# A fused residual block on one core: Lora products between the groups of x, masks and code fill by GpSimd, merges between mask and codes

**Profile.** How to read it: one execution, slowest core, us unless ns; L and a number is a source line. 1 busy time by engine, 2 the same in 40 slices (tenths; PEclk the granted TensorE clock), 3 DMA queues, 4 the chain that set the end, 5 groups by cost and what they waited for, 6 DMA issues and landing times.

```text
span 142.8 us, 2080 instructions
## 1 busy us (share of the span) xinstructions
PE 123.2 (86%) x705; PEld 105.0 (74%) x705; DVE 110.7 (78%) x250; ACT 62.5 (44%) x112; POOL 28.9 (20%) x39
## 2 busy tenths in 40 slices
PE   0396498969993999689999799999999999999991
PEld 0374485649982998689999688888888887888890
DVE  5899999919999999999757999869555555573351
ACT  0387995647503543639996700071111111111131
POOL 7400000005403644619833600000000000000000
PEclk9999959986997799999999999999999999999999
DMA  1899993198990597282700000000112111133313
GB/s 16 264 271 324 310 388 93 45 325 291 271 330 12 148 212 234 69 248 94 246 3 0 0 0 5 0 0 0 73 73 78 73 73 73 73 147 147 147 73 149
DMA packets 14379, 19.22 MB, mean 135 GB/s; under 512 B 5410, under 2 KB 5474, under 8 KB 14370
## 3 DMA queue, kind: packets, MB, share of 16 engines
q1 hardware_dynamic: 13024, 18.75, 40.2%
q0 software_dynamic: 80, 0.26, 0.8%
q10 hardware_dynamic: 1266, 0.09, 0.6%
HBM read 14.56 MB, written 4.54 MB: 134 GB/s over the span
## 4 chain that ended last, share of the span: by engine, by line
PE 53%; DVE 32%; DMA 7%; issue 3%; ACT 1%; SPq 1%; DVEq 0%
PE psC L1001 10%; PE psC L1004 10%; PE psC L1009 10%; PE psC L989 9%; DVE quant L775 6%; DVE msk L772 3%; DMA hank<-kpad 3%; DVE xT L750 3%; DVE pm L490 2%; DMA cb<-in_condB_codebook_dram 2%; DVE quant L802 2%; DVE nrm L708 2%; DMA kpad<-ksb 2%; PE psX L1025 1%; PE psX L1023 1%
## 5 line engine op out<-in xcount | busy, mean ns | idle before, releaser
L989 PE MATMUL psC<-xT,toep 128*128 128x256 f32 (+1 forms) x248 | 41.9, 330 | 5.9 <-DVE xT L750 4.7
L989 PEld LDWEIGHTS psC<-xT,toep 128*128 128x128 f32 x248 | 39.1, 203 | 8.7 <-DVE xT L750 5.3
L870 DVE SCALAR_TENSOR_TENSOR y_lo<-psC,gate,y_hi 128x512 fp32r<-128x512 f32 (+1 forms) x16 | 11.5, 716 | 18.3 <-ACT y_hi L471 18.3
L471 ACT ACTIVATE y_hi<-psC,gate 128x512 fp32r<-128x512 f32 (+1 forms) x16 | 10.3, 662 | 31.9 <-PE psC L1009 12.1
L1001 PE MATMUL psC<-mt_hi,x_hi 128*128 128x512 f32 (+1 forms) x64 | 21.8, 383 | 0.7 <-ACT x_hi L422 0.7
L1004 PE MATMUL psC<-mt_lo,x_hi 128*128 128x512 f32 (+1 forms) x64 | 21.9, 382 | 0.0
L908 PE MATMUL psC<-ident,xrows 128*128 128x128 f32 x64 | 12.1, 354 | 7.2 <-DMA xrows<-in_x_dram 7.2
L415 ACT CAST x_hi<-xT 128x512 fp32r<-128x512 f32 x15 | 9.2, 618 | 17.1 <-DVE xT L750 17.1
L450 ACT COPY toep<-hank 128x1024 f32<-128x1024 f32 x15 | 15.6, 1042 | 2.1 <-DMA hank<-kpad 1.2
L1009 PE MATMUL psC<-mt_hi,x_lo 128*128 128x512 f32 (+1 forms) x64 | 16.2, 380 | 0.0
L908 PEld LDWEIGHTS psC<-ident,xrows 128*128 128x128 f32 x64 | 9.7, 182 | 8.5 <-issue 5.9
(11 more groups left out here) (217 smaller groups left out, 169.5 us busy)
## 6 DMA issues: line engine op xcount, KB each, us to landing
hank<-kpad SPq DMA_DIRECT2D x15, 512.0 KB, 4.3
xrows<-in_x_dram SPq DMA_DIRECT2D x16, 256.0 KB, 7.1
out_dram<-osb SPq DMA_DIRECT2D x8, 256.0 KB, 2.1
out_dram<-quant SPq DMA_DIRECT2D x8, 256.0 KB, 2.0
w_in<-in_L_cond_weight_dram SPq DMA_DIRECT2D x1, 1024.0 KB, 9.3
hank<-kpad SPq DMA_DIRECT2D x2, 256.0 KB, 4.0
wsel_dram<-wsel SPq DMA_DIRECT2D x1, 256.0 KB, 5.5
wrows<-wsel_dram SPq DMA_DIRECT2D x4, 64.0 KB, 4.0
```

The lines of the kernel that those rows point to most:

```text
L471: a.activation(y_hi[:, g % 4, part], y_bank(g, step)[:, part], ACT.Copy, scale=gate[:, g:g + 1]).then_inc(S["y_hi_sb"], 1)
L870: v.scalar_tensor_tensor(y_lo[:, g % 4, part], y_bank(g, step)[:, part], gate[:, g:g + 1], y_hi[:, g % 4, part].bitcast(F32), ALU.mult, AL ...
L989: last = m.matmul(conv_bank(i, j)[:, o:o + n], toep[:, i % NSLOT, j, d * P:(d + 1) * P], xh[:, 0:n // GB, :], start=(d == 0), stop=(d == N ...
```

**Old kernel.**

| | before |
|---|---|
| median of three runs | 145.28 us (145.08 to 145.74) |
| profiled execution | 145.96 us, span 142.8 us |
| PE, DVE, ACT, POOL busy | 86%, 78%, 44%, 20% of the span |
| first impulse response, store to `kpad` | 24.09 us, lands after 2.40 us |
| first `hank` rows | issued near 26.9 us, landed after 4.15 us |
| convolution of the sixteen pairs | 31.11 to 80.1 us |
| first product with the weight | 80.78 us |

**Computes.**

```python
# 1: convolution of every channel with a kernel K built from parameters, plus u*D, masked by a length
K = 2 * einsum('hn,hnl->hl', Ct, exp(P)).real
x = x + (causal_conv(x, K) + x * D[:, None]) * (arange(L) < length0)
# 2: masked mean over L, a 5-tap convolution over channels, a sigmoid gate
x = x + x * sigmoid(conv1d(masked_mean(x, length1), conv_w))[:, :, None]
# 3: a 512 x 512 weight with a Lora delta, quantised by a codebook of 64 entries
lora_delta = lora_B @ lora_A * 0.5
thresholds = (cb[:-1] + cb[1:]) * 0.5
quantized = cb[searchsorted(thresholds, (weight + lora_delta) / scale)]
x = x + x @ (quantized * scale + lora_delta).T
# 4: a 32 x 32 matrix chosen per batch element, over channels
x = x + einsum('bct,bcd->bdt', x, weights[condition])
```

**Modification.** The loads of `lora_B` and `lora_A` go from the place behind the tenth group of `x` to ScalarE's queue. TensorE transposes `lora_B` after group 4 and does the four delta products between groups 8 and 13; ScalarE copies them to `dlt` between its copies of groups 8 to 13, and the first `kernels_out` stands behind group 15. GpSimd fills `quant` with the lowest code, converts the lengths and makes both masks; its gather of the chosen matrices waits for the last group of `x`. VectorE normalises two parts of the weight before it adds the delta to the others, and the rest behind the slots. Its merges stand between mask and codes, and the masked copies and mean products stand behind the effective weight.

```diff
-MERGES = (2, 2, 2)
-PARTS = (0, 1, 2)
@@ sync
             for g in range(NG):
                 sp.dma_start(xrows[:, g, :], x_rows[g]).then_inc(in_x[g], 16)
-                if g == 9:
-                    sp.dma_start(lb[:, :, :], lora_B.rearrange("(t p) r -> p t r", p=P)).then_inc(S["in_lb"], 16)
-                    sp.dma_start(la[:, :], lora_A).then_inc(S["in_la"], 16)
@@ gpsimd
+            pool.wait_ge(S["init"], 1)
+            g.tensor_copy(quant[:, :, :].rearrange("p t (g k) -> p (t g) k", k=P), scodes[:, 0, :].unsqueeze(2).to_broadcast([P, 16, P])
+                          ).then_inc(S["init"], 1)
+            pool.wait_ge(in_x[NG - 1], 16)
             pool.wait_ge(S["in_cond"], 16)
             g.indirect_dma_start(wsel[:, :], None, cond_W.rearrange("k c d -> k (c d)"),
                                  bass.IndirectOffsetOnAxis(ap=condi[:, 0:1].bitcast(U32), axis=0)).then_inc(S["sel_in"], 16)
+            pool.wait_ge(S["in_len"], 32)
+            g.tensor_copy(lenf[:, :, :], leni[:, :, :]).then_inc(S["len_sb"], 1)
+            pool.wait_ge(S["len_sb"], 1)
+            for c in range(NC):
+                g.tensor_scalar(keep[:, c, :], lenf[:, 0, :], pcol[:, 0:1], float(P * c), ALU.subtract, ALU.is_gt)
+                last = g.tensor_scalar(mask2[:, c, :], lenf[:, 1, :], pcol[:, 0:1], float(P * c), ALU.subtract, ALU.is_gt)
+            last.then_inc(S["masks"], 1)
...
+            pool.wait_ge(S["weff"], 4)
+            pool.wait_ge(S["masks"], 1)
             for i in range(NPAIR):
                 pool.wait_ge(S["conv_used"], i + 1 if i < NPAIR - 1 else ALL_USED)
@@ scalar
             act.dma_start(cin[0:H, :, :], C).then_inc(S["in_c"], 16)
+            act.dma_start(lb[:, :, :], lora_B.rearrange("(t p) r -> p t r", p=P)).then_inc(S["in_lb"], 16)
+            act.dma_start(la[:, :], lora_A).then_inc(S["in_la"], 16)
...
             x_evac(5)
+            act.wait_ge(S["lbT_done"], 1)
+            a.mul(lbT[:, :], psX[0][0:R, :], 0.5).then_inc(S["lbT_sb"], 1)
             square(6)
...
             x_evac(8)
-            act.wait_ge(S["lbT_done"], 1)
-            a.mul(lbT[:, :], psX[0][0:R, :], 0.5).then_inc(S["lbT_sb"], 1)
-            for g in range(9, 14):
-                x_evac(g)
-            kernels_out(0)
+            delta_evac(0)
+            x_evac(9)
+            delta_evac(1)
+            x_evac(10)
+            x_evac(11)
+            delta_evac(2)
+            x_evac(12)
+            delta_evac(3)
+            x_evac(13)
             x_evac(14)
             x_evac(15)
-            delta_evac(0)
-            delta_evac(1)
-            kernels_out(1)
-            kernels_out(2)
+            for k in range(len(K_PARTS)):
+                kernels_out(k)
...
-                    delta_evac(2)
-                    delta_evac(3)
@@ vector
+            v.tensor_scalar(scodes[:, 0, :], scale, cb[:, 0:1], None, ALU.mult).then_inc(S["init"], 1)
             dve.wait_ge(S["in_imag"], 16)
...
+            raw(0)
+            raw(1)
+            dve.wait_ge(S["scale_ready"], 1)
+            normalise(0)
+            normalise(1)
+            raw(2)
+            raw(3)
...
-            v.tensor_reduce(own[:, :], ident[:, :].rearrange("p (h b) -> p b h", b=GB), AX_X, ALU.add).then_inc(S["own_ready"], 1)
-            dve.wait_ge(S["in_len"], 32)
-            par_step(v.tensor_copy, lenf[:, :, :], leni[:, :, :])
-            dve.wait_ge(S["par_chain"], n["par_chain"])
-            for c in range(NC):
-                v.tensor_scalar(keep[:, c, :], lenf[:, 0, :], pcol[:, 0:1], float(P * c), ALU.subtract, ALU.is_gt)
-                last = v.tensor_scalar(mask2[:, c, :], lenf[:, 1, :], pcol[:, 0:1], float(P * c), ALU.subtract, ALU.is_gt)
-            last.then_inc(S["masks"], 1)
-            v.tensor_scalar(scodes[:, 0, :], scale, cb[:, 0:1], None, ALU.mult).then_inc(S["init"], 1)
-            dve.wait_ge(S["init"], 1)
             q4 = quant[:, :, :].rearrange("p t (g k) -> p (t g) k", k=P)
-            v.tensor_copy(q4, scodes[:, 0, :].unsqueeze(2).to_broadcast([P, 16, P])).then_inc(S["init"], 1)
...
             dve.wait_ge(S["codes_ready"], 1)
+            normalise(2)
+            normalise(3)
...
             for j in range(FAST_SLOTS):
-                link(v.tensor_scalar(msk[:, :, :], nrm[:, :, :], slots[:, 0, j:j + 1], None, ALU.is_gt))
+                v.tensor_scalar(msk[:, :, :], nrm[:, :, :], slots[:, 0, j:j + 1], None, ALU.is_gt).then_inc(S["dve_chain"], 1)
+                m[0] += 1
                 if j == 0:
                     dve.wait_ge(S["init"], 2)
-                link(v.copy_predicated(q4, m16, scodes[:, 1 + j, :].unsqueeze(2).to_broadcast([P, 16, P])))
+                else:
+                    merge(2 * j - 1)
+                dve.wait_ge(S["dve_chain"], m[0])
+                v.copy_predicated(q4, m16, scodes[:, 1 + j, :].unsqueeze(2).to_broadcast([P, 16, P])).then_inc(S["dve_chain"], 1)
+                m[0] += 1
...
-                for _ in range(MERGES[j] if j < len(MERGES) else 0):
-                    merge(merged)
-                    merged += 1
-                if j:
-                    for k in PARTS[j - 1:2 * j - 1]:
-                        mean_part(k)
+                merge(2 * j)
+                dve.wait_ge(S["dve_chain"], m[0])
+            merged = 2 * FAST_SLOTS - 1
...
-            parts = len(PARTS)
+            v.tensor_reduce(own[:, :], ident[:, :].rearrange("p (h b) -> p b h", b=GB), AX_X, ALU.add).then_inc(S["own_ready"], 1)
+            parts = 0
             for i in range(merged, NPAIR):
...
-                mean_part(parts)
-                parts += 1
+                for _ in range(2):
+                    if parts < i - 2:
+                        mean_part(parts)
+                        parts += 1
@@ tensor
             param_transpose(2, psB[:, 0:H]).then_inc(S["params_T"], 1)
-            for g in range(5, 8):
-                x_transposes(g)
             pe.wait_ge(S["in_lb"], 16)
...
-            for g in range(8, 12):
+            for g in range(5, 9):
                 x_transposes(g)
+            delta(0)
+            x_transposes(9)
+            delta(1)
+            x_transposes(10)
+            x_transposes(11)
+            delta(2)
             pe.wait_ge(S["params"], 3)
             pe.wait_ge(S["pow_chain"], 1)
             param_transpose(0, psB[:, 0:H])
             param_transpose(1, psB[:, H:2 * H]).then_inc(S["params_T"], 1)
-            for g in range(12, NG):
+            x_transposes(12)
+            delta(3)
+            for g in range(13, NG):
                 x_transposes(g)
             impulse_response(0)
-            delta(0)
-            delta(1)
             pe.wait_ge(S["ksb_ready"], 1)
             impulse_response(1)
             impulse_response(2)
-            delta(2)
-            delta(3)
```

More of the change, by code:

```diff
@@ L177, in cond_resid_kernel @@
             "xt_done slot_ready slot_done turned_first turned conv_done conv_used "
-            "nrm_sb init codes_ready weff wT_done mt_hi_sb mt_lo_sb masks own_ready slots_sb masked mean_part warm sel_eye shifts_ready g_hi_ready g_lo_ready hi_ready lo_ready ymean gsum_ready gmean_ready taps_ready chan gate_th gated y_hi_sb o_sb_act "
+            "nrm_sb init codes_ready weff wT_done mt_hi_sb mt_lo_sb masks own_ready len_sb slots_sb masked mean_part warm sel_eye shifts_ready g_hi_ready g_lo_ready hi_ready lo_ready ymean gsum_ready gmean_ready taps_ready chan gate_th gated y_hi_sb o_sb_act "
             "y_done y_sb o_done o_sb").split()}
@@ L425, in matrices_upper @@
             def matrices_upper(b):
+                act.wait_ge(S["own_ready"], 1)
                 act.wait_ge(S["weff"], 4)
@@ L701, in _, with raw, normalise @@
             v.reciprocal(inv_scale[:, :], scale).then_inc(S["scale_ready"], 1)
-            for t in range(4):
+            def raw(t):
                 dve.wait_ge(S["delta_sb"], t + 1)
                 v.tensor_tensor(w_in[:, t, :], w_in[:, t, :], dlt[:, t, :], ALU.add).then_inc(S["raw_ready"], 1)
-            dve.wait_ge(S["scale_ready"], 1)
-            for t in range(4):
+            def normalise(t):
                 dve.wait_ge(S["raw_ready"], t + 1)
@@ L767, in mean_part @@
                                 AX_X, ALU.add).then_inc(S["mean_part"], 1)
-            merged = 0
             dve.wait_ge(S["nrm_sb"], 4)
             for j in range(FAST_SLOTS):
-                link(v.tensor_scalar(msk[:, :, :], nrm[:, :, :], slots[:, 0, j:j + 1], None, ALU.is_gt))
+                v.tensor_scalar(msk[:, :, :], nrm[:, :, :], slots[:, 0, j:j + 1], None, ALU.is_gt).then_inc(S["dve_chain"], 1)
+                m[0] += 1
                 if j == 0:
                     dve.wait_ge(S["init"], 2)
-                link(v.copy_predicated(q4, m16, scodes[:, 1 + j, :].unsqueeze(2).to_broadcast([P, 16, P])))
+                else:
[3 more added lines that the diff above has]
+                m[0] += 1
                 if j == 0:
@@ L831, in _ @@
```

(7 more changed lines are left out.)

**Predicted.** The prediction took TensorE's convolution products for sixteen pairs to set the end until 80.1 us. Its terms -4.7 - 1.5 + 2.2 = -4.0 us gave 141.3 us, range 139.3 to 143.6 us.

**After the run.** Change in run time: +2.0%.

The changed kernel takes 148.46 us (147.54 to 149.64, four runs) against 145.51 us (145.08 to 146.09) before: a ratio of 1.0205 with an interval of 1.0108 to 1.0301. It is slower; the interval leaves open whether by more or by less than 2%. The profiled execution took 149.2 us, its span 147.0 us. In all that follows a median is over all executions, and a ratio compares only the executions within 1.5% of the fastest of each kernel, since some executions run at a lower granted clock than others of the same kernel.

What follows compares the result with a forecast made beforehand.

Steps and rivals of the forecast that it cites:

- The gain in the convolution: TensorE's convolution: 4.7 us of waits for merges go, and 1.5 us more if the clock stays up, together 6.2 us.
- VectorE's first comparison: VectorE's start on the codes: at 40.74 us before, it should start near 36 us, so every merge comes in time.
- the price of the front: Ahead of the convolution: ScalarE's queue sends the first impulse response about 2.2 us later, so the convolution starts near 33.3 us.
- The rival: ScalarE sends the first response 3.5 us later, convolution clock stays 0.87 as GpSimd holds merges back: 146.4 us; slower given 0.06.

**Why the prediction was wrong.**

The forecast was 141.3 us, 4.0 us faster; the kernel became 2.95 us slower, 148.46 us. The main cause is that TensorE's clock fell to half ahead of the convolution, where the change had put the Lora products into TensorE's queue in front of the work that starts the convolution. With sixteen useless transposes in the idle time ahead of the first product, and nothing else changed, the clock stayed full through the products and the kernel took 141.92 us, 6.5 us less. One execution of the change without them, with only GpSimd's code fill moved later, kept its clock by itself and took 141.53 us.

**The gain in the convolution was right, with some luck.** It was put at 6.2 us: 4.7 us of waits for merges, and 1.5 us because the clock would no longer fall behind them. The stretch from the first convolution matmul to the first product with the weight went from 49.7 to 42.6 us, 7.0 us less: 4.7 us less idle time of TensorE, and 2.3 us less busy time for the same matmuls, at a mean clock of 0.96 instead of 0.93. No wait for a merge was left. The luck is in the start. VectorE's first comparison, forecast for 36 us, came at 41.81 us, later than the 40.74 us of the kernel before; it was in time for the merges because the convolution itself started only at 42.22 us. With the Lora order put back and the fill late, the first comparison was at 37.76 us, the convolution started at 32.71 us, TensorE waited 1.6 us for merges and the stretch took 43.1 us. With the old order of merges and mean products in that kernel, and GpSimd's masked copies beside the codes again, it took 45.7 us. So these together gave 2.6 us. Of the other 4.0 us, 3.1 us are busy time of TensorE, at a mean clock of 1.00 against 0.93 in the kernel before, and 0.9 us are waits.

**The step that failed is the price of the front.** The prediction said that the first impulse response would leave later by 2.2 us, by ScalarE's queue, and put TensorE's third delta product inside those 2.2 us; it gave TensorE's queue no price of its own and counted no half clock ahead of the convolution. The 2.2 us do not even follow from its own parts: six copies of 0.52 us less a wait of 1.24 us are 1.9 us, before the earlier scaling is taken off. Measured were 11.7 us (the copy of the response at 35.41 us instead of 23.70 us), by TensorE's queue. Profiled executions of three kernels split it:

- At full clock, with twelve useless transposes in the wait and the fill moved behind the masks, the response came at 26.52 us, 2.8 us late. This is what the prediction had at 2.2 us, and its mechanism was half right: ScalarE did copy it without a wait, behind a copy of the fourth delta product, for which it had waited, and three groups of `x`. But TensorE's response was ready only at 26.48 us, also 2.8 us later than the 23.66 us before, so TensorE's queue with the delta products would have held it as long by itself.
- With the early fill and sixteen transposes, still at full clock, it came at 28.02 us, 1.5 us more, and 1.2 us more than the 26.83 us of the execution that kept its clock with the fill late and no transposes added. GpSimd's fill of `quant`, at 8.24 us, took 1.89 us, and a VectorE operation of two columns that started with it took 1.88 us instead of 0.14 us, in the middle of the parameter chain. The prediction gave the fill no price. The Trainium skill says, on the page "SBUF — State Buffer", section "Who interferes with whom", that a VectorE instruction with two SBUF inputs contends with a GpSimd instruction that reads SBUF, and that the port pair they share is locked exclusively; that the two end together, at 10.13 and 10.14 us, agrees.
- The half clock is the rest, 35.41 - 28.02 = 7.4 us. TensorE had the first nine groups of `x` done by 16.3 us and waited 2.8 us for ScalarE to scale `lora_B`. Behind that wait the clock was 0.50 for 15 us (19.1 to 34.2 us), the level of 1.2 GHz. A delta product then took 2.04 us; at full clock it took 1.09 us here, and two of them 1.98 us behind the first response in the kernel with the Lora order put back. Three stood ahead of the parameter transposes, for which VectorE waited 5.4 us, and the fourth ahead of the first response. In the run at full clock with the early fill that wait was 1.2 us.

The Trainium skill, on the page "TensorE: Matmul & The Clock Gate", section "What's actually happening", names two levels, 1.2 and 2.4 GHz, set by how busy TensorE has been; the factor of about two between 2.04 and 1.09 us agrees.

**It takes both, the wait and the products.** With the Lora order put back alone TensorE had a wait of 2.1 us too and ran at half clock until 25.8 us in the profiled execution, but only transposes were in that stretch, and the kernel took 141.46 us. With the fill moved alone the products stayed where they are: four executions took 141.53, 146.25, 146.36 and 149.15 us at mean clocks of 0.988, 0.938, 0.941 and 0.907. So one program lands on either side of the kernel before, and its three slower executions had the lower mean clocks; where in them the clock was low, no trace shows.

**The rival had the right side and the wrong reason.** It let ScalarE send the response 3.5 us late and the convolution run at a clock of 0.87, with GpSimd's masked copies holding merges back, for 146.4 us. GpSimd held nothing back: VectorE's waits for it were 0.8 and 0.4 us in all, and TensorE had no wait for a merge. In the convolution the mean clock was 0.96; the long stretch at half clock was ahead of it.

**What stays open.** With the Lora order put back and the fill late, the kernel took 140.40 us, 0.9643 of the time before (0.9563 to 0.9723). The convolution still started at 32.71 us instead of 31.11 us there. The first response left 1.6 us later there (25.31 against 23.70 us), and with the old order of merges as well it left at 25.01 us and the convolution started at 32.82 us. Whether the earlier loads of the Lora matrices, the masks or the later gather do that was not tried. The clock is open too. The kernel before had a stretch at half clock in the same place, soon after a wait of 1.97 us, but only 3.2 us long and with transposes alone in it:

```profile
17.80:21.00 3.20, 3.20 (x16) 2.79 (x15) 3.20 (x16) 3.20 (x7) 0.00 (x0) 0.50 1.06 388
```

Why it lasted past 34 us in the changed kernel, why the clock held in one execution with a wait of 2.2 us, and why one execution took 146.77 us, at a mean clock of 0.917, even with the wait filled and the fill late, no run shows.

**What to carry to other kernels.**

Before work is put into TensorE's queue ahead of what starts a long stage, read the granted clock of that stretch and ask what TensorE will wait for just before it: a wait of 2.8 us made a 1 us product cost 2 us, four times, on the path to the end. An engine that has time to spare on the whole (TensorE was ahead by 2.8 us) may have none for the order of its queue, so price the queue of every engine between the moved work and the stage, at both clocks. An operation given to an idle GpSimd was not free here: it held VectorE for 1.9 us in the chain to the first response, so look at what VectorE does in the same microseconds.

**What the runs showed that was not expected.**

- Sixteen fp32 transposes of 128 x 128, in the idle 2.8 us, kept the granted clock at 1.00 through the next 9 us, where it had been 0.50: 6.5 us less time, by work that nothing uses.
- TensorE, 8.88 us busy of 8.90 us by the profile, stayed at a granted clock of 0.50 through all of it and 6 us beyond (19.1 to 34.2 us). Being busy again did not bring the clock back at once in this mix of products and transposes.
- One VectorE operation on 128 x 2 elements took 1.88 us beside a GpSimd copy of 128 x 2048, and 0.14 us without it. Moved behind the masks, the same fill met another small operation: 1.91 us on 63 x 63 elements at 27.82 us, beside the fill of 2.18 us at 27.47 us; it took 0.21 us in the kernel before.
- VectorE's predicated copy of 128 x 2048 took 3.37 to 3.41 us with GpSimd's masked copies running beside its start, and 2.43 to 2.67 us with GpSimd idle.
